# Query norms by a power on GpSimd, and four-bit weights unpacked behind each head's bias

## What was changed

The inverse root of a head's query norms is no longer iterated on VectorE. VectorE writes the mean square plus epsilon into `q_var`, and GpSimd raises it to the power -0.5 into `q_rstd` (`query_root`), for head h + 1 ahead of normalising the probabilities of head h. This holds for all 32 heads. VectorE waits for the power (`q_root`) before it multiplies the bias. `rsqrt_and_unpack` becomes `unpack`, the same four operations in a linked row, and its place in a step is behind the bias of that head, ahead of the copy of an output.

```diff
--- before.py
+++ after.py
@@ -170,6 +170,7 @@
         newton = sb("newton", [P, 3, 64])
 
         q_rstd = sb("q_rstd", [P, HEADS, CB])
+        q_var = sb("q_var", [P, 2, CB])
         neg_max = sb("neg_max", [P, HEADS, CB])
         row_sum = sb("row_sum", [P, HEADS, CB])
         k_ss = sb("k_ss", [P, HEADS, CB])
@@ -317,7 +318,7 @@
             sem("p_norm"), sem("pt_mm"), sem("pt_cp"), sem("ot_mm"), sem("ot_cp"))
 
         centring, wq_mm, wq_cp = sem("centring"), sem("wq_mm"), sem("wq_cp")
-        mask_set, gqk_set, ss_read = sem("mask_set"), sem("gqk_set"), sem("ss_read")
+        mask_set, gqk_set, ss_read, q_root = sem("mask_set"), sem("gqk_set"), sem("ss_read"), sem("q_root")
 
         g_mm, u_mm, g_act, h_done, d_mm = sem("g_mm"), sem("u_mm"), sem("g_act"), sem("h_done"), sem("d_mm")
 
@@ -1293,7 +1294,17 @@
                 if n == 8:
                     for h in range(8):
                         low_m(h)
+                def query_root(h):
+
+                    pool.wait_ge(ss_read, base + h + 1)
+                    nc.gpsimd.tensor_tensor(q_rstd[:, h, :], q_var[:, h % 2, :], minus_half.broadcast_to([P, CB]), ALU.pow)\
+                        .then_inc(q_root, 1)
+
+                if s == 0:
+                    query_root(0)
                 for h in range(HEADS):
+                    if s == 0 and h + 1 < HEADS:
+                        query_root(h + 1)
                     pool.wait_ge(rs, base + h + 1)
                     v = p_ring[h % 4].rearrange("p (b k) -> p b k", b=CB)
                     nc.gpsimd.tensor_tensor(v, v, broadcast(row_sum[:, h, :], [P, CB, P]), ALU.mult)\
@@ -1592,42 +1603,18 @@
                     i = stt(x, y, gate, x, ALU.mult, ALU.add)
                 i.then_inc(resid_done, 1)
 
-            def rsqrt_and_unpack(dst, v, scale, eps, width, ss_index, p, high):
-
-
-
-
-
-                x, y, t = (newton[:, k, 0:width] for k in range(3))
+            def unpack(p, high):
+
                 packed, block_scale = fp4_slot[p % 3]
                 bits, biased = fp4_tmp[0], fp4_tmp[1]
                 if not high:
                     dve.wait_ge(ld[f"fp4_{p % 3}"], 32 * (p // 3 + 1))
-                ts(x, v, scale, eps, ALU.mult, ALU.add).then_inc(ss_read, 1)
-                u0 = mark(ts(bits.bitcast(I32), packed.bitcast(I32), 24 if high else 28, 6,
-                             ALU.logical_shift_left, ALU.arith_shift_right))
-                dve.wait_ge(ss_read, ss_index)
-                r1 = mark(ts(t.bitcast(I32), x.bitcast(I32), 1, None, ALU.logical_shift_right))
-                dve.wait_ge(v_chain, u0)
-                u1 = mark(ts(bits.bitcast(U32), bits.bitcast(U32), 0x81C00000, None, ALU.bitwise_and))
-                dve.wait_ge(v_chain, r1)
-                r2 = mark(ts(y.bitcast(I32), t.bitcast(I32), -1.0, RSQRT_SEED, ALU.mult, ALU.add))
-                dve.wait_ge(v_chain, u1)
-                u2 = mark(ts(biased, bits, 2.0 ** -120, 2.0 ** 126, ALU.add, ALU.mult))
-                dve.wait_ge(v_chain, r2)
-                r3 = mark(tt(t, y, y, ALU.mult))
-                dve.wait_ge(v_chain, u2)
+                link(ts(bits.bitcast(I32), packed.bitcast(I32), 24 if high else 28, 6,
+                        ALU.logical_shift_left, ALU.arith_shift_right))
+                link(ts(bits.bitcast(U32), bits.bitcast(U32), 0x81C00000, None, ALU.bitwise_and))
+                link(ts(biased, bits, 2.0 ** -120, 2.0 ** 126, ALU.add, ALU.mult))
                 stt(ff0[p // 4][:, high, 512 * (p % 4):512 * (p % 4) + 512], biased, -64.0, block_scale,
                     ALU.add, ALU.mult).then_inc(fp4_done, 1)
-                dve.wait_ge(v_chain, r3)
-                link(stt(t, t, -0.5, x, ALU.mult, ALU.mult))
-                link(stt(y, t, 1.5, y, ALU.add, ALU.mult))
-                link(tt(t, y, y, ALU.mult))
-                link(stt(t, t, -0.5, x, ALU.mult, ALU.mult))
-                link(stt(y, t, 1.5, y, ALU.add, ALU.mult))
-                link(tt(t, y, y, ALU.mult))
-                link(stt(t, t, -0.5, x, ALU.mult, ALU.mult))
-                link(stt(dst, t, 1.5, y, ALU.add, ALU.mult))
                 dve.wait_ge(fp4_done, 2 * p + high + 1)
 
             def keys0(a, b):
@@ -1670,11 +1657,7 @@
                         if s == 0:
                             dve.wait_ge(ss_mm, base + h + 1)
                             ss = bank[6][:, :].rearrange("p (b k) -> p b k", b=CB)[:, :, 0]
-                            k = HEADS * c + h
-                            if k < 24:
-                                rsqrt_and_unpack(q_rstd[:, h, :], ss, 1.0 / P, 1e-5, CB, base + h + 1, k // 2, k % 2)
-                            else:
-                                link(rsqrt(q_rstd[:, h, :], ss, 1.0 / P, 1e-5, CB, base + h + 1))
+                            ts(q_var[:, h % 2, :], ss, 1.0 / P, 1e-5, ALU.mult, ALU.add).then_inc(ss_read, 1)
                     h = i - 2
                     if 0 <= h < HEADS:
                         dve.wait_ge(ex, base + h + 1)
@@ -1693,11 +1676,15 @@
                         link(nc.vector.tensor_reduce(neg_max[:, h, :], sc.rearrange("p (b k) -> p b k", b=CB), AX,
                                                      ALU.max))
                         if s == 0:
+                            dve.wait_ge(q_root, base + h + 1)
                             stt(neg_max[:, h, :], neg_max[:, h, :], -1.0, q_rstd[:, h, :], ALU.mult, ALU.mult)\
                                 .then_inc(nb, 1)
                         else:
                             ts(neg_max[:, h, :], neg_max[:, h, :], -float(P) ** -0.5, None, ALU.mult)\
                                 .then_inc(nb, 1)
+                    h = i - 1
+                    if s == 0 and 0 <= h < HEADS and HEADS * c + h < 24:
+                        unpack((HEADS * c + h) // 2, h % 2)
                     h = i - 4
                     if 0 <= h < HEADS:
                         dve.wait_ge(ot_mm, base + h + 1)
```

## What the kernel has to compute

```python
def rmsnorm(x, g, eps=EPS):
    var = jnp.mean(jnp.square(x), axis=-1, keepdims=True)
    return x * jax.lax.rsqrt(var + eps) * g
...
q = (hidden_states @ Wq).reshape(B, Sq, H, D)       # 16 heads of 128, 8 batches of 128 rows
k = (encoder_hidden_states @ Wk).reshape(B, Skv, H, D)
v = (encoder_hidden_states @ Wv).reshape(B, Skv, H, D)
q = rmsnorm(q, gq)
k = rmsnorm(k, gk)
scores = jnp.einsum('bqhd,bkhd->bhqk', q, k) * scale
attn = jax.nn.softmax(scores, axis=-1)
out = jnp.einsum('bhqk,bkhd->bqhd', attn, v)
...
return out @ Wo
```

```python
vals = NVFP4_LUT[idx]
vals = vals.reshape(N, K // block, block) * scales[:, :, None]
```

## The kernel as it stood

| | |
|---|---|
| time, median of 3 runs | 1254.86 us (1252.56 to 1255.51) |
| the profiled execution, its time | 1253.42 us |
| the profiled execution, its span | 1250.8 us |
| busy: PE, DVE, ACT, POOL | 1093.6 (87%), 788.0 (63%), 613.4 (49%), 396.1 (32%) us |
| chain that ended last: PE, DVE, ACT, POOL | 60%, 23%, 9%, 2% |
| first stretch of heads, 53 to 162 us: PE, DVE, ACT, POOL busy | 99.04, 88.95, 63.42, 16.65 us |
| second stretch, 211 to 300 us: PE, DVE, ACT, POOL busy | 81.21, 72.44, 55.69, 15.30 us |

### Profiler output for the unedited kernel

One profiled execution on the slowest core, in us unless ns is written; L12 is line 12 of the kernel. 1 busy time (PEld: TensorE's weight loads), 2 busy tenths in 40 slices (PEclk: granted clock), 3 DMA queues, 4 the chain that ended last, 5 costly groups with the idle time before them and its releaser, 6 DMA issues.

```text
span 1250.8 us, 18249 instructions
## 1 busy us (share of the span) xinstructions
PE 1093.6 (87%) x5996; PEld 812.5 (65%) x5996; DVE 788.0 (63%) x2111; ACT 613.4 (49%) x1998; POOL 396.1 (32%) x433
## 2 busy tenths in 40 slices
PE   7689996799899999677778998996869999789998
PEld 2467763588788887355567987984535455557775
DVE  5789836885266666546766716718775666586645
ACT  6456542575222211466655615612347778654442
POOL 0311103111232000888723301204057776562000
PEclk9889998999999999699999999998889999999999
DMA  8011100010100000300031000002000000000000
GB/s 298 20 50 35 51 1 1 18 28 1 43 1 1 1 1 10 160 1 2 1 128 80 2 1 1 2 1 98 1 1 2 1 2 1 1 1 1 0 18 17
DMA packets 14012, 33.67 MB, mean 27 GB/s; under 512 B 4064, under 2 KB 7776, under 8 KB 12896
## 3 DMA queue, kind: packets, MB, share of 16 engines
q1 hardware_dynamic: 13920, 32.52, 7.3%
HBM read 31.47 MB, written 1.05 MB: 26 GB/s over the span
## 4 chain that ended last, share of the span: by engine, by line
PE 60%; DVE 23%; ACT 9%; issue 4%; POOL 2%; DMA 1%; DVEq 0%; SPq 0%; ACTq 0%; POOLq 0%
PE bank L498 9%; PE bank L666 7%; PE bank L762 5%; PE bank L889 5%; PE bank L700 4%; PE bank L730 4%; ACT S L1052 2%; PE bank L513 2%; ACT S L1225 2%; PE bank L909 2%; DVE H L1481 2%; DVE S L1481 2%; PE bank L576 2%; DVE neg_max L1693 2%; DVE newton L1488 2%
## 5 line engine op out<-in xcount | busy, mean ns | idle before, releaser
L1299 POOL TENSOR_TENSOR S<-S,row_sum 128x512 f32<-128x512 f32 x64 | 66.6, 1041 | 298.0 <-DVE row_sum L1682 168.1
L1225 ACT ACTIVATE S<-bank,n_max 128x128 f32<-128x128 f32 (+1 forms) x384 | 134.4, 368 | 33.5 <-DVE n_max L2039 31.1
L889 PE MATMUL bank<-H 128*128 128x512 f32 (+1 forms) x192 | 109.6, 658 | 17.8 <-ACT S L1221 7.1
L1417 POOL TENSOR_TENSOR S<-S,n_sum 128x512 f32<-128x512 f32 (+2 forms) x104 | 103.8, 998 | 56.2 <-DVE n_sum L2049 55.7
L2039 DVE TENSOR_REDUCE n_max<-bank 128x4 f32<-128x512 f32 (+1 forms) x96 | 64.1, 667 | 81.6 <-PE bank L889 80.9
L498 PE MATMUL bank<-A,H 128*128 128x256 f32 x512 | 114.0, 380 | 0.0
L498 PEld LDWEIGHTS bank<-A,H 128*128 128x128 f32 x512 | 96.0, 190 | 14.1 <-issue 1.4
L1052 ACT ACTIVATE S<-bank,neg_max,q_rstd 128x128 f32<-128x128 f32 x128 | 56.9, 454 | 77.2 <-DVE neg_max L1488 77.2
L513 PE MATMUL bank<-xT,A 128*128 128x512 f32 x128 | 65.9, 639 | 21.4 <-ACT S L1035 19.5
L1225 ACT ACTIVATION_READ_ACCUMULATOR S<-bank,n_max 128x1 f32 x384 | 80.9, 211 | 0.0
L909 PEld LDWEIGHTS bank<-consts,S 128*128 128x128 f32 (+1 forms) x400 | 50.5, 143 | 46.5 <-issue 40.2
(11 more groups left out here) (287 smaller groups left out, 2802.0 us busy)
## 6 DMA issues: line engine op xcount, KB each, us to landing
Bw<-in_L_wo SPq DMA_DIRECT2D x2, 2048.0 KB, 12.8
Bw<-in_moe_w SPq DMA_DIRECT2D x1, 3072.0 KB, 13.9
A<-in_moe_w SPq DMA_DIRECT2D x1, 2992.0 KB, 10.1
A<-in_L_wq SPq DMA_DIRECT2D x1, 2048.0 KB, 11.7
Bw<-in_L_wqT SPq DMA_DIRECT2D x1, 2048.0 KB, 7.8
x_sb<-in_x SPq DMA_DIRECT2D x2, 512.0 KB, 8.7
A<-in_L_wk SPq DMA_DIRECT2D x1, 1024.0 KB, 7.4
Bw<-in_L_wvT SPq DMA_DIRECT2D x1, 1024.0 KB, 6.6
```

Source lines behind the costliest of these rows:

```text
L889: mm = nc.tensor.matmul(dst[:, 0:w], nqx[s][t % 2][:, f, g, :], kbd[f][t % 2][:, 0:w], start=True, stop=True)
L1225: e = nc.scalar.activation(np_ring[gi % 6][:, cols], bank[3 + gi % 2][:, cols], ACT.Exp, bias=n_max[:, gi % 6, u:u + 1], accum_out=n_sum[: ...
L1299: nc.gpsimd.tensor_tensor(v, v, broadcast(row_sum[:, h, :], [P, CB, P]), ALU.mult)\
L1417: nc.gpsimd.tensor_tensor(v, v, broadcast(n_sum[:, gi % 6, 0:m], [P, m, w]), ALU.mult)\
```

## Measured

Faster: a run takes 1.6% less time than it did.

The changed kernel takes 1234.3 us (median of 4 runs, 1232.63 to 1236.24), the kernel before 1254.58 us beside it. The ratio is 0.9841, with a 95% interval of 0.9822 to 0.9860: 20 us, or 1.6%, faster. The profiled execution took 1234.85 us, its span is 1231.8 us against 1250.8.

What follows compares the result with a forecast made beforehand. VectorE was taken to bound the 24 heads with unpacking, TensorE the last eight. Of 17.1 us of TensorE waits, 7 us in the first stretch and 4.5 in the second return: 11.5 us, so 1243.4 us, range 1237.5 to 1250.0.

Steps and rivals of the forecast that it cites:

- What bounds the loops: First attention's head loops: VectorE sets the pace in 24 heads with unpacking, 5.46 us; TensorE in the last eight, 5.27.
- the rate gains only 0.15 us a head; the larger part is the 2.3 us by which the bias comes earlier: Heads with unpacking: small rate gain; the earlier bias hides more moments and layer norm, shortening each loop's start and tail.
- The price of a head: Heads with unpacking: bias about 2.6 us after the read, unpack 2.1, copy 0.6, together 5.3 us a head.
- two thirds of 17.1 us: TensorE's waits before projections and transposes, both loops: two thirds back, 7 us in the first, 4.5 in the second.
- The rival: 24 heads with unpacking: GpSimd's operations delay VectorE, cycle some 5.7 us, 5 us lost, 1260 us; slower by over 0.3%: 0.04.

Runs made afterwards that it cites:

- a kernel whose bias ended 3.69 us after the read: The changed kernel with the Newton chain back on VectorE, no power on GpSimd, the unpack left behind the bias: 1267.77 us, ratio 1.0108.
- one with 3.50: The changed kernel with the power kept on GpSimd but each head's unpack put back ahead of its bias: 1239.47 us, ratio 0.9876.

## Review

### Why the direction was right and the size too small

**What bounds the loops: the engine right, its pace not.** The prediction said that VectorE sets the pace in the 24 heads with unpacking, at 5.46 us a head, and that TensorE, at 5.27 us, does in the last eight. The last eight heads are unchanged at 5.27 us. But 5.46 us was one interval of two that alternate. In the kernel before, the read of the sums at 128.39 us is followed by reads at 133.85 and at 139.61:

```profile
136.26 1.98 PE L513 MATMUL bank<-xT,A 128*128 128x512 f32 x4 [0.24 <-ACT S L1035]
...
139.61 0.16 DVE L1484 TENSOR_SCALAR newton<-bank 128x4 f32<-128x4 f32 x1 [0.23 <-PE bank L539]
```

That is 5.46 and 5.76 us, a mean of 5.61 us a head. In every second head TensorE waited for ScalarE (which had waited for the bias) and VectorE then for TensorE's sums. In the changed kernel VectorE needs 4.89 us and no longer sets the pace; TensorE does, at 5.27 us. Where VectorE's cycle is longer it still decides: 5.87 us a head with the power computed twice (1258.3 us), 6.31 us with the Newton chain on VectorE and the unpack linked behind the bias (1267.8 us).

**The cause of the gain.** It is that the Newton chain left VectorE for a GpSimd that had little to do, so that VectorE's cycle fell below TensorE's. The power on GpSimd alone, with the unpack still ahead of the bias, gives 1239.5 us, 15.0 of the 20.2 us. The new order alone, with the chain kept, makes the kernel 13.3 us slower than before. Both together give 1234.3 us; of the further 5.2 us the traces of the two loops show 2.0 for the order, and 4.0 us of difference in the spans lie far behind the loops, in code that is the same.

**The step "the rate gains only 0.15 us a head; the larger part is the 2.3 us by which the bias comes earlier": wrong.** The bias does come earlier, by 2.7 us (2.26 us after the read instead of 4.95). But a kernel whose bias ended 3.69 us after the read, earlier than the 4.95 of before, was slower than before, and one with 3.24 us was 19 us slower than one with 3.50. What the runs with a longer and a shorter row of VectorE show in its place is its cycle, the time from one read of the sums to the next. In the steady heads, those with unpacking away from the start of a loop and from the layer norm, TensorE's interval from head to head shrank by 0.34 us (5.61 to 5.27), not the 0.15 of 5.46 less 5.3, and VectorE has 0.38 us a head beyond that with which it catches up. TensorE's waits of 2.16 and 2.58 us behind the moments of the layer norm are gone, as the prediction expected of that place; with the power computed twice and a bias at 3.24 us, a wait of 0.95 us stood there again in both loops. What stays open is how much a bias at 4.95 us would cost with a short row, since no run kept it so late. The wait in every second head says that it cost something; in the steady heads I estimate at most the 0.15 us between 5.46 and 5.61.

**The price of a head: the operations close, the cycle too high.** The forecast was a power of at most 1.04 us, with the normalising at once behind it and the bias product standing until that ends. The power took 1.01 us, and the product begun at 124.72 us ended at 125.46, with the GpSimd operation of 124.40 (to 125.44). But the cycle was put at 5.3 us, no shorter than TensorE's 5.27, which leaves no room to catch up, and it is 4.89; the largest part of the difference is the bias, 2.26 us after the read and not 2.6. The Trainium skill says in "SBUF — State Buffer", section "SBUF: two separate sides", that VectorE and GpSimd share one pair of ports as an exclusive lock, held for a whole instruction, and that a VectorE operation with two SBUF inputs needs it against a GpSimd operation that reads SBUF; by that rule the product waits for the normalising, and the trace agrees (0.74 us for an operation whose shortest execution is 0.16 us).

**The term "two thirds of 17.1 us": too small.** Of the waits before projections and transposes 2.7 us are left, so that 14.4 came back, 84%, where 11.5 were forecast.

**The term that was missing: 5.5 us of TensorE's own busy time.** The forecast's sum, 11.5 us, counted waits alone. But some waits had slowed the matmuls behind them as well. In the kernel before, TensorE's timeline shows it; the last row of the fence is the usual length:

```profile
62.27 2.89 PE L513 MATMUL bank<-xT,A 128*128 128x512 f32 x4 [2.65 <-ACT S L1035]
64.95 1.06 PE L526 MATMUL bank<-consts,H 128*128 128x128 f32 x4
65.80 1.45 PE L539 MATMUL bank<-ones,S 128*128 128x128 f32 x8
...
68.42 1.88 PE L513 MATMUL bank<-xT,A 128*128 128x512 f32 x4
```

and again behind 2.16 us of waiting:

```profile
86.80 0.88 PE L565 MATMUL bank<-consts,S 128*128 128x128 f32 x4 [2.16 <-POOL S L1299]
87.47 1.91 PE L576 MATMUL bank<-S,ctx_tok 128*128 128x128 f32 x8
89.70 2.37 PE L513 MATMUL bank<-xT,A 128*128 128x512 f32 x4 [0.31 <-ACT S L1035]
```

The mean granted clock behind these two waits, and behind a third one of 2.58 us at 245.13 us:

```profile
62.27:67.09 4.82, 4.82 (x16) 0.65 0.33 109
...
86.80:91.50 4.70, 4.38 (x16) 0.64 0.17 50
...
245.13:250.00 4.87, 3.52 (x18) 1.00 0.00 0
```

Of the first two stretches the larger part ran at the 1.2 GHz level, the rest at 2.4 GHz; behind the third wait the clock stayed at 2.4 GHz, so not every wait of this length brings the half clock. Behind the waits of 1.35 us and less a projection group took 1.98 us, or 0.1 us more than usual; only the group at 89.70 us is still among the slow ones. A delay put into a kernel that had no wait there showed the half clock again: 3.88 us of waiting, and then a projection group of 3.78 us instead of 1.88. The Trainium skill says in "TensorE: Matmul & The Clock Gate", section "What's actually happening", that the array runs at 1.2 GHz after it has been idle and at 2.4 GHz when busy; the trace agrees behind the waits of 2.65, 2.16 and 3.88 us, and behind that of 2.58 us the lower level did not appear.

The half clock is only a part of the 5.5 us (186.46 us of busy time before, 180.92 after). By an estimate from the rows above, a mean of 0.65 over 4.82 us and of 0.64 over 4.70 us cost 3.4 us, and both stretches are gone. The half clock at the start of each loop stayed and cost more than before: the mean was 0.68 instead of 0.81 in the first 8 us of the first loop, and 0.62 over 7.49 us instead of 0.65 over 7.37 us in the second, 1.3 us together. The rest of both loops ran at 1.00. So the clock gives back some 2.1 us. The other 3.4 us are at the full clock, in groups such as those of 1.98 us; they are not accounted for one by one, and the ends of matmuls in a profile are modelled.

**The sum as measured.** By the profiled executions: 14.3 us of idle time and 5.5 us of busy time less in the two loops, 0.9 us more between them, 0.1 less behind them, 19.0 us of span. Between the loops the scaling of the keys, eight operations each on VectorE and GpSimd at once, took 11.56 us instead of 10.81 on VectorE; why is not shown. The medians differ by 20.3 us; the remaining 1.3 us are within the scatter of the runs, which is 3.0 and 3.6 us for the two kernels.

**The rival.** The strongest way to the other side was that GpSimd's two operations would fall into the unpack and stretch VectorE's cycle to some 5.7 us, for 1260 us. They run beside the row inverse, the row maxima and the bias product; the second ends at 125.44 us, where the unpack begins (125.38). The price named for such a cycle came out near the measured one: with a second power, and VectorE waiting 1.50 us for the root, the cycle was 5.87 us and the kernel took 1258.3 us. Part of that is luck: 5.87 us against the 5.46 that the prediction took for the pace would cost nearly 10 us in 24 heads, and against the 5.61 of the steady heads 6 us; 3.7 us were measured.

### What to carry to other kernels

Read a pace over several periods: here 5.46 us was the shorter of two intervals that took turns, and their mean was 5.61. When two engines run nearly level (here 5.61 and 5.27 us a head), time taken off the slower one is worth more than the difference of the two rates, since the room also swallows irregular work such as a layer norm at one head; and time put back costs as much, here 24 us for 1.0 us a head. An interleaved chain of small operations hides bulk work in its links, so moving the bulk work elsewhere pays only if the chain goes too. Where TensorE waits for microseconds at a time, look at the granted clock behind each wait, and where it is halved, add the slower matmuls to the price of the wait (1.7 us each behind the waits of 2.65 and 2.16 us, 2.4 us behind that of 3.88 us, nothing behind that of 2.58 us).

### What the runs showed of the hardware

- A power over four columns on GpSimd took 1.01 us when VectorE worked on small operands or PSUM beside it, and 1.22 us when the first 512-column operations of the unpack ran beside it (125.29 us in the run with the unpack ahead). The unpack was not longer for it.
- The same code at the same place was granted different clocks in two kernels: the stretch of 14.1 us late in the kernel ran at a mean of 0.99 in the changed kernel and took 15.9 us at 0.68 in the one with the unpack ahead. Differences of a few microseconds between two kernels can lie far behind the change.
